# Later issue of the sorted rows and later step sizes in a fused selective-scan and convolution kernel

## The edit

Three things move. On SyncE load_rows is issued behind all four stores and the first three loads of input, no longer behind the second store and the first load. On ScalarE softplus, and on VectorE scan_abs and scan_dt, move from quarter 1 to quarter 2 of the front.

```diff
@@ fin, SyncE
                 for m in range(KT + 1):
                     if c is not None and m < KT:
                         store_result(c, m)
+                    if a is not None and m == KT:
+                        load_rows(a)
                     if b is not None and m >= 1:
                         load_x1(b, m - 1)
-                    if a is not None and m == 1:
-                        load_rows(a)
@@ front, ScalarE
-                    if a is not None and b is not None and m == 1:
+                    if a is not None and b is not None and m == 2:
                         softplus(b)
```

## What the kernel has to compute

```python
def layer0(x, ...):                      # x + layer0(gn(x))
    xz = silu(einsum('oc,bchw->bohw', in_proj_w, x) + in_proj_b)
    x_ssm, res, gate = split(xz, 3, axis=1)
    xf = silu(depthwise_conv3(x_ssm, dw_w) + dw_b)          # over 1024 tokens
    x_h = gather_last(xf by head, perm)                     # tokens sorted per head
    dbc = gather_last(dbc_w @ xf + dbc_b, perm)             # step, B, C per head
    dt = softplus(dbc[:, :, 0]); B_t, C_t = dbc[:, :, 1:9], dbc[:, :, 9:]
    y = selective_scan(x_h, dt, -exp(A_log), B_t, C_t, Dparam)
    y = gather_last(y, argsort(perm))
    return silu(out_proj_w @ (y * silu(gate) + res) + out_proj_b)

x = x + layer0(gn(x))                    # gn: group norm, 32 groups
x = x + (weight @ gn(x) + bias)          # the last 1x1 product
```

## Where the time went without the edit

| what | before |
|---|---|
| time, median of 3 | 1558.07 us |
| the profiled execution's own time | 1557.13 us |
| its span | 1555.3 us |
| mean granted TensorE clock | 0.913 |
| PE busy | 1249.6 us (80%) |
| DVE busy | 819.7 us (53%) |
| ACT busy | 712.5 us (46%) |
| POOL busy | 426.5 us (27%) |
| load of the sorted rows (xp<-rows), 1092.0 KB each, to landing | 7.9 us |
| load of a quarter of input (x<-in_x), 512.0 KB each, to landing | 4.7 us |
| store of a quarter of result (out<-x), 512.0 KB each, to landing | 3.3 us |

### Profiler output for the unedited kernel

The page is one execution under the profiler, slowest core; times in us unless marked ns, Lnnn a source line. Parts: engine busy times, 40 slices in busy tenths (PEclk is TensorE's granted clock), DMA queues, the critical chain, the costliest instruction groups (busy, mean ns, idle before and its releaser), DMA issues. The chain is left out here.

```text
span 1555.3 us, 15999 instructions
## 1 busy us (share of the span) xinstructions
PE 1249.6 (80%) x5389; PEld 630.3 (41%) x5389; DVE 819.7 (53%) x1209; ACT 712.5 (46%) x974; POOL 426.5 (27%) x524
## 2 busy tenths in 40 slices
PE   0645454899989998898899898899889968988986
PEld 0222231454435453445345453545345433543442
DVE  4864572736465556555464656555564525354222
ACT  3333442633772465544572375345563445334223
POOL 0032147110822065202612073204610262104200
PEclk9877676999999999999999999999999988998997
DMA  6205207210643037200742037201711073104001
GB/s 212 82 27 172 54 27 253 64 45 1 205 156 82 1 114 246 54 27 15 250 112 63 0 128 231 54 27 61 246 45 38 14 252 76 48 0 162 28 1 55
DMA packets 83169, 144.81 MB, mean 93 GB/s; under 512 B 25504, under 2 KB 58288, under 8 KB 80944
## 3 DMA queue, kind: packets, MB, share of 16 engines
q1 hardware_dynamic: 69392, 109.45, 22.5%
q0 software_dynamic: 12288, 34.68, 6.8%
q10 hardware_dynamic: 1440, 0.05, 0.1%
HBM read 92.18 MB, written 51.98 MB: 93 GB/s over the span
## 5 line engine op out<-in xcount | busy, mean ns | idle before, releaser
L667 PE MATMUL c_ps<-u,out_w 128*128 128x512 f32 x512 | 229.5, 605 | 3.4 <-DVE u L1265 3.4
L531 PE MATMUL c_ps<-xn,in_w 128*128 128x512 f16 x512 | 200.5, 392 | 38.4 <-ACT gt L860 27.1
L532 PE MATMUL c_ps<-xn,in_w 128*128 128x512 f16 x512 | 200.7, 392 | 0.0
L533 PE MATMUL c_ps<-xn,in_w 128*128 128x512 f16 x512 | 200.4, 391 | 0.0
L531 PE MATMUL a_ps<-decay,in_w 128*128 128x512 f16 x256 | 107.4, 420 | 79.8 <-ACT rows_sb L796 69.6
L879 ACT ACTIVATE rt<-c_ps,out_b 128x512 f32<-128x512 f32 x64 | 44.0, 687 | 235.2 <-PE c_ps L667 235.2
L1436 POOL DMA_INDIRECT rows<-rows_sb,idx_a x128 | 139.3, 1088 | 36.9 <-issue 30.5
L667 PEld LDWEIGHTS c_ps<-u,out_w 128*128 128x128 f32 x512 | 99.6, 196 | 122.1 <-issue 114.9
L1377 POOL DMA_INDIRECT yg<-y_rows,idx_c x128 | 127.2, 994 | 38.1 <-issue 37.0
L1273 DVE TENSOR_TENSOR x<-x,rt 128x512 f32<-128x512 f32 x64 | 44.3, 692 | 172.7 <-ACT rt L879 172.7
L1351 POOL TENSOR_TENSOR rs<-gv,cst 128x4 f32<-128x4 f32 (+1 forms) x11 | 14.7, 1333 | 390.3 <-DVE gv L1072 379.2
(11 more groups left out here) (186 smaller groups left out, 2272.4 us busy)
## 6 DMA issues: line engine op xcount, KB each, us to landing
xp<-rows SPq DMA_DIRECT2D x16, 1092.0 KB, 7.9
xa<-in_x SPq DMA_DIRECT2D x8, 2048.0 KB, 10.2
rows_sb<-c_rows SPq DMA_DIRECT2D x64, 256.0 KB, 4.5
y_rows<-xp SPq DMA_DIRECT2D x16, 1024.0 KB, 4.6
x<-in_x SPq DMA_DIRECT2D x32, 512.0 KB, 4.7
out<-x SPq DMA_DIRECT2D x32, 512.0 KB, 3.3
xn<-in_in_w SPq DMA_DIRECT2D x1, 2048.0 KB, 7.9
rows<-rows_sb,idx_a POOLq DMA_INDIRECT x128, 2.6
```

The costliest lines, as they stand in the source:

```text
L531: nc.tensor.matmul(out, w[:, 0, kt, cols], hi[kt], start=kt == 0, stop=False)
L532: nc.tensor.matmul(out, w[:, 0, kt, cols], lo[kt], start=False, stop=False)
L533: mm = nc.tensor.matmul(out, w[:, 1, kt, cols], hi[kt], start=False, stop=kt == KT - 1)
L667: mm = nc.tensor.matmul(c_ps[c_bank(use)][:, :], out_w[:, kt, m * P:(m + 1) * P], u[:, kt, :], start=kt == 0, stop=kt == KT - 1)
```

## Timing with the edit

The edit cost 1.9% of the run time.

The kernel after takes 1585.26 us (median of 4, 1583.61 to 1586.82), and the kernel before took 1558.88 us beside it (1553.75 to 1559.79). The ratio on record, taken over the runs, is 1.0193, 95% interval 1.0171 to 1.0214; the two medians by themselves give 1.0169. The kernel after is slower, by 26 us in the medians; whether it is by 2% stays open. The profiled execution of the kernel after has a span of 1583.5 us against 1555.3, and a mean granted clock of 0.902 against 0.913.

The account below looks back on a forecast made before the run. It took TensorE's stops in the front, for ScalarE and then the step sizes, as the bound. Plus 8 us over six full stages and about 3 us in the stage after gave plus 11, shaded to plus 9: 1567 us, range 1543 to 1580.

Parts of the forecast that it names:

- the 5.4 us stop of TensorE for the banks: Front, next batch's products: TensorE stands 5.4 us while ScalarE waits 7.8 us for input; claimed to go with the change.
- six products would end near 952 us and not 959: Front, TensorE: with ScalarE freeing the banks on time, six products end near 952 instead of 959.
- VectorE's start: Front: VectorE cannot start before 943.2, waiting for GpSimd's first quarter, which the change does not move.
- stand about 6.5 us again: Front, before the last product: TensorE waits for the step sizes' right-hand side, some 6.5 us, only later.
- the net cost of a full step: Six full stages: last product ends near 964.5 against 962.3, a 0.8 us wait goes; net plus 1.3 us each.
- VectorE's chain: Front, from 943.2: three low halves (1.2 us each), three convolutions (3.4 each), 1.6 us for step sizes; ready near 958.8.
- the low clock at 1.9 us: Front, TensorE after its later stop: 1.9 us charged for the low clock up to the last product's end.
- the small matmuls at 1.0 us: Front, TensorE, between the later stop and the last product's end: 1.0 us of small matmuls.
- step 8, which begins with the sorted rows: Stage after the last input batch: VectorE begins with the sorted rows, which arrive about 3 us later.
- Shading the sum of 11 us down to 9: Whole kernel: the summed loss of plus 11 us was shaded to plus 9 for the forecast.
- The way to the other side: Front: later stop shorter or clock kept up, 3 us less in each of six stages, 1543 us; faster by over 0.5%: 0.27.

## Review

### Why the prediction gave the right sign and too small a loss

The forecast was 1567 us, in a range of 1543 to 1580; measured are 1585.26 us. The main cause of the 26 us is the move of the step sizes behind the third convolution. TensorE issues the eighth input product only behind two small groups of matmuls. They read dt, but in the program they wait for the signal that d_rhs is written, 0.7 us after dt. That wait was nothing before and is now 4.4 to 6.4 us in each full step (steps 2 to 7), and the product behind it then runs mostly or wholly at 1.2 GHz. With that move alone the kernel took 1601.52 us; with the new order on SyncE alone it took 1558.81 us, beside 1556.73 before. With the whole change and the small matmuls issued behind the eighth product it took 1566.29 us and not 1585.26, and the fronts of the six full steps, up to the first gate result, took 218.1 us together, as before, and not 241.9. The second cause is the late issue of the rows ahead of step 8: put back in that one place, 6.2 us came back.

The starts and ends given below are those of step 6. It starts at 934.62 us in the trace before and at 948.59 us in the trace after, so 13.97 us are taken off the latter.

- The prediction said that the 5.4 us stop of TensorE for the banks would go. Half of it did: 2.8 us stay in step 6, and 31.2 of 47.6 us over the six full steps, since ScalarE then waits for the first convolution. It also wrote that six products would end near 952 us and not 959; it is the seventh that ended at 958.9 us, and it now ends at 954.1. Neither enters its sum, since the last product hangs on d_rhs. VectorE's start did not move, as forecast.
- It said that TensorE would stand about 6.5 us again, later, for d_rhs. This mechanism was right: 6.3 us in step 6. That the size agrees is luck, for both ends of the stop come later than forecast: it runs from 954.1 to 960.4 us and not from 952 to 958.8.
- The step that failed is the net cost of a full step, put at 1.3 us: the path over d_rhs to the end of the eighth product was too short in two terms, and in step 6 the product is taken up at 967.2 us and not at 964.5. The first term is VectorE's chain. It put d_rhs at 958.8 us (its own terms add up to 958.6), and d_rhs came at 960.15. The chain was sized from rows in which GpSimd was mostly waiting for input. With the input there earlier, GpSimd's normalisation runs beside VectorE, and three of VectorE's operations took 2.21, 2.02 and 2.02 us, not 1.23, 1.28 and 1.28; that is 2.5 us more. The writing of d_rhs itself took 0.69 and not 1.41 us.
- The second term is what stands behind d_rhs. It charged the low clock at 1.9 us and the small matmuls at 1.0 us. The clock stayed at 0.50 through the whole product, which took 5.2 us, a charge of 2.6; from the first small matmul to the start of the product it was 1.5 us.
- Against the net of 1.3 us for each full step, 8 us in six, measured are 17.4 us, 2.9 each, unevenly from 0.4 to 5.3. The front of step 6 ends 4.6 us later (the first gate result is taken up at 986.48 - 13.97 = 972.5 and not at 967.9), and the step as a whole is 3.9 us longer. Over the six steps the fronts are 23.8 us longer and the parts behind them 6.4 us shorter; what shortens these was not isolated.
- It left step 1 out, which has no third batch but runs the same eight products and the same step sizes. There TensorE waits 3.2 us for d_rhs, the eighth product again runs slowly, and 5.7 us are lost by the start of step 2. The kernel with the small matmuls behind the eighth product gives back all of it. After the six full steps, whose miss is 17.4 against 8 us, this omission of 5.7 us is the largest miss of the sum.
- It gave step 8, which begins with the sorted rows, about 3 us. The rows were issued 4.4 us later relative to the step, and behind the input loads they also took longer to land (10.0 and 12.1 us for the two, 6.2 and 10.6 before). VectorE starts 6.4 us later and the step is 5.7 us longer.
- Shading the sum of 11 us down to 9 rested on no row. The terms as measured are 5.7 + 17.4 + 5.7 = 28.8 us, and the two spans differ by 1583.5 - 1555.3 = 28.2 us.
- The way to the other side, a shorter stop with the clock kept up, did not come: the clock read 0.57 and then 0.50.

The order on SyncE by itself is not a bad one. With it alone steps 2 to 7 are 8.7 us shorter together in the profile, and step 8 is 8.2 us longer. Whether both gains can be had, with the rows early only ahead of step 8 and the step sizes left in quarter 1, was not tried.

### What to carry to other kernels

When a computation moves later in one engine's order, look for the in-order engine that reads it and for what stands behind that read: a tiny matmul that waits holds back every large one behind it. When a wait for a transfer is removed, work out again who runs at the same time, and count the steps at both ends of the pipeline, where the same code has other neighbours. The rows or buffers that open the last step may deserve another place in the queue than in the steady state.

### What the runs showed of the hardware

VectorE slows beside GpSimd. In step 6 of the kernel after, the last of the three operations of a convolution (line 1143) took 2.02 us in quarters 0 and 1, while GpSimd ran, and 1.28 us in quarter 2, when GpSimd was idle. GpSimd's timeline in the same front:

```profile
957.12 1.19 POOL L1392 TENSOR_SCALAR rt<-x,cur 128x1024 f32<-128x1024 f32 x1
...
960.13 2.27 POOL L1392 TENSOR_SCALAR gt<-x,cur 128x1024 f32<-128x1024 f32 x1
...
965.37 2.27 POOL L1392 TENSOR_SCALAR rt<-x,cur 128x1024 f32<-128x1024 f32 x1
```

The slow operations of VectorE (957.16, 961.46 and 966.70) each begin while one of these is under way, and each ends 1.06 to 1.08 us behind the end of it. The Trainium skill, page SBUF — State Buffer, section SBUF: two separate sides, says that the port pair which VectorE and GpSimd share is an exclusive lock, taken by a VectorE operation with two SBUF inputs only against a GpSimd operation that reads SBUF, and that the loser blocks. The trace agrees in kind: in two of the three pairs GpSimd's operation of 1.19 us takes 2.27 us as well, so each side waits in turn.

In step 6 of the kernel after, TensorE's clock fell in a stop of 6.3 us and was still at its lower level in the last matmul of the next product, 6.2 us after work had resumed (974.34 to 980.49 us). Behind the stop of 2.8 us ahead of the seventh product the matmuls started 0.21 to 0.23 us apart. In step 6 of the kernel with the small matmuls behind the eighth product, a stop of 3.7 us was followed by matmuls 0.43 us apart in the gate's first product, for 3.4 us. The Trainium skill, page TensorE: Matmul & The Clock Gate, section Back-to-back issue gap, gives the isolated distance of two matmuls as the columns divided by 1.2 GHz when cold and by 2.4 GHz plus 2.5 ns when warm. For 512 columns the trace agrees, with 0.43 and 0.21 to 0.22 us.
